# Attention beside a mixture of experts: token blocks loaded by four, and scatters spread over steps

### Which function is being tuned?

```python
xn = layernorm(x)
# attention
q, k, v = split(xn @ W_qkv + b_qkv)                    # 16 heads of 8
s = q @ k.T / sqrt(8) + rel_bias[clip(i - j, -128, 128) + 128]
attn = softmax(s) @ v @ W_out + b_out
# experts, DFF = 256
topv, topi = top_k(xn @ Wg.T, 2); w = softmax(topv)
h = silu(xn @ W1[e].T + b1[e]) * (xn @ W2[e].T + b2[e])
ffn = sum over the two e of w_e * (h @ W3[e].T + b3[e])
out = x + attn + ffn
```

### What does the change do?

The token blocks of four expert tiles are loaded by one set of five DMAs, in place of five for each tile, into a buffer of two such sets. The expert number is read once for both weight loads, and the ring of W3 has eight places in place of four. The rows of the output bias are loaded once, and a matrix with a 2 in the rows of the tile's expert picks them, in place of a load for each tile. The 32 scatters are issued in nine steps of GpSimd's program, and its additions to the second half of V behind them, where all stood ahead of the first step. The six casts of the far bias go from GpSimd to ScalarE, and GpSimd's clearing of `v_aug` waits for the first eight normalised tiles.

```diff
--- before.py
+++ after.py
@@ -87,12 +87,17 @@
 TURN = {(ITERS - 2, 3): 0, (ITERS - 2, 4): 1, (ITERS - 1, 6): 2}
 PROJECT = {(ITERS - 1, 3): 0, (ITERS - 1, 4): 1, (ITERS - 1, 7): 2}
 ADD = {(ITERS - 1, 5): 0, (ITERS - 1, 6): 1}
+SCATTER = {(0, 5): (0, range(0, 6)), (0, 6): (0, range(6, 9)), (0, 7): (0, range(9, 12)), (1, 0): (0, range(12, 16)),
+           (1, 1): (1, range(0, 3)), (1, 2): (1, range(3, 6)), (1, 3): (1, range(6, 9)), (1, 4): (1, range(9, 12)),
+           (1, 5): (1, range(12, 16))}
 V_GROUP = PAIRS
 DRAIN = 2
 RING = 4
 X_SLOTS = ETILES
 XCOLS = D + 2
-METAS = GROUPS
+GROUP = 4
+METAS = 3 * GROUP
+W3S = 2 * RING
 
 assert GROUPS % RING == 0 and HALVES == 2
 assert MOE_FIRST + ETILES + DRAIN < ITERS * GROUPS - PAIRS
@@ -176,8 +181,10 @@
         wqkv_sb = sb("wqkv_sb", [P, 3 * D])
         wg_sb = sb("wg_sb", [P, EXPERTS])
         w12_ring = sb("w12_ring", [P, RING, GV])
-        w3_ring = sb("w3_ring", [P, RING, FT, D])
-        b3_ring = sb("b3_ring", [P, RING, D], BF16)
+        w3_ring = sb("w3_ring", [P, W3S, FT, D])
+        b3_rows = sb("b3_rows", [P, D], BF16)
+        hot_cols = sb("hot_cols", [P, ETILES, 32], BF16)
+        own = sb("own", [P, EXPERTS])
         bqk_sb = sb("bqk_sb", [P, 2])
         bv_sb = sb("bv_sb", [P, D])
         bo_sb = sb("bo_sb", [P, D])
@@ -190,7 +197,6 @@
         iota = const_f[:, 3 * P + HEADS:]
         before = sb("before", [P, P], BF16)
         ones = sb("ones", [P, P], BF16)
-        twos = sb("twos", [P, P], BF16)
         k_aug = sb("k_aug", [P, HG, SEQ], BF16)
         q_aug = sb("q_aug", [P, HG, SEQ], BF16)
         v_aug = sb("v_aug", [P, TILES, VCOLS])
@@ -235,9 +241,9 @@
         b123_sb = sb("b123_sb", [EXPERTS, BIASES])
         b3_r = sb("b3_r", [EXPERTS, D])
         b3_p = sb("b3_p", [EXPERTS, PARTS, D], BF16)
-        diag = sb("diag", [EXPERTS, 2, EXPERTS])
-        range_e = sb("range_e", [EXPERTS, 2])
-        tile_hot = sb("tile_hot", [EXPERTS, 2, ETILES])
+        diag = sb("diag", [P, 2, EXPERTS])
+        range_e = sb("range_e", [P, 2])
+        tile_hot = sb("tile_hot", [P, 2, ETILES])
         absmax = sb("absmax", [P, 2, NCH])
         sq2 = sb("sq2", [P, 2])
         okc = sb("okc", [HEADS, 8])
@@ -252,13 +258,12 @@
         o_norm = room[:, 0:TOK].rearrange("p (k b r) -> p k b r", k=NCH, r=32)
         oT = room[:, TOK:2 * TOK]
         at = 2 * TOK
-        xtok = room[:, at:at + RING * D].rearrange("p (r d) -> p r d", r=RING)
-        at += RING * D
+        xtok = room[:, at:at + 2 * GROUP * D].rearrange("p (r d) -> p r d", r=2)
+        at += 2 * GROUP * D
         xT = room[:, at:at + 2 * P].rearrange("p (r d) -> p r d", r=2)
         at += 2 * P
         tanh_g = room[:, at:at + 2 * DFF].rearrange("p (r d) -> p r d", r=2)
-        at += 2 * DFF
-        gated = room[:, at:at + 2 * DFF].rearrange("p (r d) -> p r d", r=2)
+        gated = sb("gated", [P, 2, DFF])
 
         qk_r = probs[:, 0:2, :].rearrange("p n (s t) -> p n s t", s=2)
         const_sb = probs[0:1, 2, 0:SEQ // 2].bitcast(BF16)
@@ -286,7 +291,7 @@
 
         ld_x = [sem(f"ld_x{i}") for i in range(NCH)]
         ld_wqkv, ld_bqk, ld_bv, ld_bo, ld_rel = sem("ld_wqkv"), sem("ld_bqk"), sem("ld_bv"), sem("ld_bo"), sem("ld_rel")
-        ld_wg, ld_b123, ld_wo = sem("ld_wg"), sem("ld_b123"), sem("ld_wo")
+        ld_wg, ld_b3, ld_b123, ld_wo = sem("ld_wg"), sem("ld_b3"), sem("ld_b123"), sem("ld_wo")
         ld_toep, ld_toep_rest = sem("ld_toep"), sem("ld_toep_rest")
 
         pool_chain, dve_chain = sem("pool_chain"), sem("dve_chain")
@@ -325,7 +330,7 @@
         scores_ready, near_added, probs_ready = sem("scores_ready"), sem("near_added"), sem("probs_ready")
         pv_done, pv_saved, o_rcp_ready, o_normed = sem("pv_done"), sem("pv_saved"), sem("o_rcp_ready"), sem("o_normed")
 
-        tok_loaded = [sem(f"tok_loaded{i}") for i in range(RING)]
+        tok_loaded = [sem(f"tok_loaded{i}") for i in range(2)]
         w3_loaded = [sem(f"w3_loaded{i}") for i in range(RING)]
         w12_loaded = [sem(f"w12_loaded{i}") for i in range(RING)]
         tile_turned, gv_ready, tanh_ready = sem("tile_turned"), sem("gv_ready"), sem("tanh_ready")
@@ -463,6 +468,9 @@
                 sp.dma_start(sum_view[:, CT * n:CT * (n + 1), :], x_sb[:, CT * n:CT * (n + 1), :]).then_inc(sum_stored, 16)
             for hg in range(1, NHG):
                 load_toep(hg * HG, (hg + 1) * HG, ld_toep_rest)
+            sp.wait_ge(b3_stored, 16)
+            sp.wait_ge(b3_clear, 1)
+            sp.dma_start(b3_rows[0:PARTS * EXPERTS, :], b3_dram.rearrange("a e f -> (a e) f")).then_inc(ld_b3, 16)
 
             def next_rows(it, g):
 
@@ -476,57 +484,50 @@
                     load_k(it + 1, 1)
                     load_q(it + 1, 1)
 
-            def load_tokens(m, r):
-
-                rows = xslot_dram[ds(m * P, P), :]
-                if going(m, METAS):
-
-                    sp.wait_ge(summed, 16 * (m - METAS + 1))
-                sp.dma_start(meta[:, m % METAS, :], rows[:, D:XCOLS]).then_inc(tok_loaded[r], 16)
+            def load_tokens(n):
+
+                tiles = range(n * GROUP, min((n + 1) * GROUP, ETILES))
+                rows, done = xslot_dram[tiles[0] * P:(tiles[-1] + 1) * P, :], tok_loaded[n % 2]
+                if n >= 2:
+
+                    sp.wait_ge(tile_turned, (n - 1) * GROUP)
                 for b in range(P // 32):
-                    sp.dma_start(xtok[32 * b:32 * (b + 1), r, :].rearrange("j (a i) -> j a i", i=32),
-                                 rows[:, 32 * b:32 * (b + 1)].rearrange("(a j) i -> j a i", j=32)).then_inc(tok_loaded[r], 16)
+                    sp.dma_start(xtok[32 * b:32 * (b + 1), n % 2, 0:len(tiles) * D].rearrange("j (a i) -> j a i", i=32),
+                                 rows[:, 32 * b:32 * (b + 1)].rearrange("(a j) i -> j a i", j=32)).then_inc(done, 16)
+                if n >= METAS // GROUP:
+
+                    sp.wait_ge(summed, 16 * (tiles[0] - METAS + GROUP))
+                sp.dma_start(meta[:, tiles[0] % METAS:tiles[0] % METAS + len(tiles), :],
+                             rows[:, D:XCOLS].rearrange("(t p) c -> p t c", p=P)).then_inc(done, 16)
 
             def load_weights(m, r):
 
                 e = sp.value_load(expert_i[0:1, ds(m, 1)], min_val=0, max_val=EXPERTS - 1)
                 sp.dma_start(w12_ring[:, r, :], w12_t[ds(e, 1), :, :].rearrange("e p f -> (e p) f")).then_inc(w12_loaded[r], 16)
-
-            def load_output_weights(m, r):
-
-                e = sp.value_load(expert_i[0:1, ds(m, 1)], min_val=0, max_val=EXPERTS - 1)
-                if going(m, RING):
-
-                    sp.wait_ge(y_done, m - RING + 1)
-                sp.dma_start(w3_ring[:, r, :, :], w3_t[:, ds(e, 1), :, :].rearrange("p e f d -> p (e f) d")).then_inc(w3_loaded[r], 16)
-                sp.dma_start(b3_ring[0:PARTS, r, :], b3_dram[:, ds(e, 1), :].rearrange("a e d -> a (e d)")).then_inc(w3_loaded[r], 16)
+                if going(m, W3S):
+
+                    sp.wait_ge(y_done, m - W3S + 1)
+                sp.dma_start(w3_ring[:, m % W3S, :, :], w3_t[:, ds(e, 1), :, :].rearrange("p e f d -> p (e f) d")).then_inc(w3_loaded[r], 16)
 
             def step(it, g):
                 m = tile_of(it, g)
                 if isinstance(m, int) and m == -3:
 
                     sp.wait_ge(experts_ready, 1)
-                    sp.wait_ge(b3_stored, 16)
-                    sp.wait_ge(b3_clear, 1)
                     for r in range(RING - 1):
                         load_weights(r, r)
                 if isinstance(m, int) and m == -2:
 
                     sp.wait_ge(scattered, 16 * TOPK * TILES)
-                    for r in range(RING - 1):
-                        load_tokens(r, r)
+                    load_tokens(0)
+                if m >= 1 and m % GROUP == 1 and m // GROUP + 1 <= (ETILES - 1) // GROUP:
+                    load_tokens(m // GROUP + 1)
                 if going(m, 1 - RING):
-                    if going(m, 1):
-
-                        sp.wait_ge(tile_turned, m)
-                    if not isinstance(m, int) or m >= 0:
-                        load_tokens(m + RING - 1, buffer_of(g, 1 - RING, RING))
+                    if m >= 0:
                         if going(m, 1):
 
                             sp.wait_ge(gv_ready, m)
                         load_weights(m + RING - 1, buffer_of(g, 1 - RING, RING))
-                if going(m, -1):
-                    load_output_weights(m + 1, buffer_of(g, -1, RING))
                 if it < ITERS - 1:
                     next_rows(it, g)
 
@@ -574,13 +575,8 @@
             pool.tensor_copy(fardelta[:, 3:3 + PARTS], fardelta_b[:]).then_inc(delta_ready, 1)
             pool.memset(onec[:], 1.0).then_inc(ones_ready, 1)
             pool.memset(ones[:], 1.0).then_inc(ones_ready, 1)
-            pool.memset(twos[:], 2.0).then_inc(ones_ready, 1)
-
-            pool.wait_ge(delta_ready, 2)
-            for r in range(PARTS):
```

(58 more changed lines are left out.)

### What does the profiler show before the change?

One profiled execution on the slowest core, in us unless ns is written; L12 is line 12 of the kernel. 1 busy time (PEld: TensorE's weight loads), 2 busy tenths in 40 slices (PEclk: granted clock), 3 DMA queues, 4 the chain that ended last, 5 costly groups with the idle time before them and its releaser, 6 DMA issues.

```text
span 457.2 us, 13776 instructions
## 1 busy us (share of the span) xinstructions
PE 360.8 (79%) x5363; PEld 179.0 (39%) x5363; DVE 244.4 (53%) x653; ACT 299.1 (65%) x524; POOL 222.7 (49%) x267
## 2 busy tenths in 40 slices
PE   5788999700999996967878679695895968969996
PEld 5456333200322453533434335252452525534424
DVE  8897867501248454832558316483164832739084
ACT  1366989600899995756757558476493865839882
POOL 8546517677000275455645547456275545736100
PEclk9789999955799997989989889799797988979999
DMA  6467996311024253444444534444444444453311
GB/s 149 98 175 203 204 296 172 103 52 36 2 76 107 36 114 85 93 109 90 114 93 100 115 77 110 92 101 103 89 103 102 94 114 99 86 125 84 99 45 48
DMA packets 78451, 47.92 MB, mean 105 GB/s; under 512 B 33724, under 2 KB 72828, under 8 KB 78369
## 3 DMA queue, kind: packets, MB, share of 16 engines
q1 hardware_dynamic: 70833, 41.68, 36.3%
q0 software_dynamic: 6640, 4.69, 7.3%
q10 hardware_dynamic: 912, 0.66, 0.7%
HBM read 34.17 MB, written 13.02 MB: 103 GB/s over the span
## 4 chain that ended last, share of the span: by engine, by line
SPq 29%; PE 28%; DVE 12%; issue 10%; POOL 7%; ACT 7%; DMA 6%; ACTq 0%; DVEq 0%; POOLq 0%
SPq L487 11%; PE ps L1395 10%; PE ps L1318 8%; POOL xslot_dram L653 7%; ACT probs L794 6%; DMA b_ring<-b_dram 3%; SPq L492 3%; DVE ps L969 3%; DVE xn_row L857 3%; PE ps L1342 3%; DMA k_aug<-far_dram 2%; SPq L405 2%; SPq L501 2%; SPq L497 2%; SPq L493 2%
## 5 line engine op out<-in xcount | busy, mean ns | idle before, releaser
L794 ACT ACTIVATE probs<-ps 128x512 f32<-128x512 f32 x384 | 203.6, 607 | 101.3 <-DVE ps L969 95.9
L1395 PE MATMUL ps<-q_aug,k_aug 128*32 128x512 bf16 x2048 | 169.8, 405 | 47.7 <-ACT probs L794 26.2
L1318 PE MATMUL ps<-probs,v_aug 128*32 128x512 f32 x1024 | 141.5, 630 | 0.7 <-ACT probs L794 0.7
L1395 PEld LDWEIGHTS ps<-q_aug,k_aug 128*32 128x32 bf16 x2048 | 52.7, 100 | 166.9 <-ACT probs L794 72.5
L969 DVE SCALAR_TENSOR_TENSOR ps<-ps,ndelta,toep 128x256 f32<-128x256 f32 (+2 forms) x160 | 74.6, 514 | 43.4 <-PE ps L1395 42.3
L969 DVE SCALAR_TENSOR_TENSOR ps<-ps,toep 128x384 f32<-128x384 f32 (+2 forms) x160 | 65.2, 453 | 49.8 <-PE ps L1395 48.8
L798 ACT ACTIVATE probs<-ps 128x1024 f32<-128x1024 f32 x64 | 63.6, 1026 | 25.8 <-PE ps L1395 25.7
L665 POOL DMA_INDIRECT sum_dram<-ytok,meta x39 | 61.9, 1586 | 36.8 <-DVE ytok L1109 27.1
L681 POOL TENSOR_TENSOR room<-room,gv_sb 128x256 f32<-128x256 f32 x39 | 28.8, 738 | 81.9 <-ACT room L802 81.9
L1356 PE MATMUL ps<-w_ring,hid 128*32 128x128 f32 x624 | 27.6, 301 | 34.3 <-DMA b_ring<-b_dram 34.2
L1342 PE MATMUL ps<-room,w_ring 128*32 128x128 f32 x1248 | 44.4, 287 | 0.0
(11 more groups left out here) (139 smaller groups left out, 239.5 us busy)
## 6 DMA issues: line engine op xcount, KB each, us to landing
w_ring<-in_w_t SPq DMA_DIRECT2D x39, 256.0 KB, 2.7
w_ring<-in_w_t SPq DMA_DIRECT2D x39, 128.0 KB
q_aug<-parts_dram SPq DMA_DIRECT2D x144, 32.0 KB
k_aug<-parts_dram SPq DMA_DIRECT2D x48, 96.0 KB
toep<-ext_dram SPq DMA_DIRECT2D x4, 768.0 KB, 4.0
parts_dram<-room SPq DMA_DIRECT2D x8, 384.0 KB, 3.2
xslot_dram<-free_row SPq DMA_DIRECT2D x1, 2535.0 KB, 15.1
room<-xslot_dram SPq DMA_DIRECT2D x156, 16.0 KB, 1.9
```

Source lines behind the costliest of these rows:

```text
L794: act.activation(p[:, j2 * CHUNK:(j2 + 1) * CHUNK], ps[:, 2 * (h % 2) + j2, :], ACT.Exp, scale=QSCALE).then_inc(probs_ready, 1)
L1318: last = mm(ps[32 * h:32 * h + VROW, PV_BANKS[c], :], v_aug[:, b * BLOCKS + j, at:at + VROW], probs[:, (g % 2) * HG + h, j2 * CHUNK:(j2 + ...
L1395: last = mm(ps[strip:strip + 32, 2 * (h % 2) + j2, :], k_aug[:, h, j * P + strip:j * P + strip + 32], q_aug[:, h, c * CHUNK:(c + 1) * CHUN ...
```

### How fast was the old version?

| | before |
|---|---|
| time, median of 3 (lowest to highest) | 458.93 us (457.34 to 460.04) |
| profiled execution, time and span | 459.01 us, span 457.2 us |
| busy: PE, DVE, ACT, POOL | 360.8, 244.4, 299.1, 222.7 us |
| chain that ended last, by engine | SPq 29%, PE 28%, DVE 12%, issue 10%, POOL 7%, ACT 7%, DMA 6% |
| chain, costliest lines | SPq L487 11%, PE L1395 10%, PE L1318 8%, POOL L653 7% |
| POOL L653, the scatter of rows | x32, 30.9 us busy, 966 ns each |
| ACT in 150 to 420 us | 512-column exponentials 130.0 us, 1024-column ones 40.3 us, tanh 16.3 us |
| POOL in 150 to 420 us, mean of one | scatter-add 1587 ns, three products 738, 729 and 731 ns |
| DVE L857, second eight tiles | 3.70 us from 22.89 us |
| POOL L582, six casts | 5.82 us from 9.35 us |
| SPq L405, nine issues of Q rows | 3.09 us from 280.33 us |
| granted TensorE clock by stretch | 0.67 in 100 to 130 us, 1.00 in 130 to 150 us, 0.87 to 0.94 in 180 to 420 us |
| DMA share by stretch | 1.00 in 40 to 74 us, 0.42 to 0.50 in 180 to 420 us |

### Did it help?

New time over old: 0.765, so faster.

| | before | after |
|---|---|---|
| time, median (lowest to highest) | 459.24 us (457.34 to 460.04) | 350.54 us (349.18 to 354.38) |
| ratio after / before, 95% interval | | 0.765 (0.759 to 0.772) |
| span of the profiled execution | 457.2 us | 347.4 us |

A forecast was written before the change was run, and what follows sets the result against it. The prediction took SyncE's queue in steps 18 to 56, and GpSimd's 32 scatters before that, to bound the kernel. Gains of 69 us (tiles), 23 (stall) and 2 (first normalised tiles) sum to 94, giving 365 us, range 350 to 385.

The forecast's parts named there:

- The forecast pace after: Expert tiles, steps 18 to 56: from 6.87 to about 5.05 us a step, 69 us less over 38 steps.
- the queue's work for a tile: SyncE's issues per expert tile, K and Q rows included: cut to some 3.8 us a step, less than ScalarE's 4.67.
- ScalarE would set the new pace: Expert tiles: ScalarE's 4.67 us a step and the exchange with DVE and PE set the pace, about 5.05 us.
- Larger loads: Token loads on SyncE's queue, each bringing four tiles: estimated at 0.95 us for each of the four large ones.
- The forecast's way to a slower kernel: Four-tile token loads occupy SyncE's queue over four times as long, steps 7.2 us, scatters delay GpSimd: 470 us; slower 0.02.
- The stall in front: Before the expert tiles: PE's 25.6 us wait behind GpSimd's 32 scatters nearly all goes, 23 us less.
- the prologue: First eight normalised tiles: about 4 us in place of 8.53, partly given back by ScalarE's six casts, 2 us less.
- likeliest miss: Expert tiles: a smaller gain, with GpSimd's 3.8 us a step and its chained scatter-adds as the next limit.

### Why was the prediction right, and where a term was off?

**The main cause is SyncE's issue time in the stage of the expert tiles.** Before, each of 39 expert tiles cost at least 5.24 us of SyncE's program (five token loads, two weight loads, a bias load, two reads of the expert number), as where nothing lasted longer than usual:

```profile
207.55 0.33 SPq L485 DMA_DIRECT2D meta<-xslot_dram  x1
...
212.80 0.33 SPq L485 DMA_DIRECT2D meta<-xslot_dram  x1
...
218.04 0.33 SPq L485 DMA_DIRECT2D meta<-xslot_dram  x1
```

The K and Q loads of an iteration took about 10 us more over eight tiles, 1.25 each; and token issues that lasted up to 1.9 us in place of the usual 0.43 added 0.35 us a tile (151 of them took 78.6 us, where 65.2 would be usual). The sum is 6.84 us, and the tiles came every 6.87 us. From 150 to 420 us the queue waited for other engines for 3.0 us in all. The forecast took 5.59 us from one tile, which held one longer issue (0.71 us in place of 0.36). What makes some issues long no run shows; that part could come from the transfers.

Only the part of the change for the queue, put into the kernel before, took the time from 459 to 387.7 us and the tiles to 4.94 us each. Two more runs, of one execution each, tell the time of the issuing engine from that of the transfers: four register reads more for each tile, with no DMA added, slowed the tiles of the new kernel from 4.92 to 6.12 us (350.5 to 400.5 us), and the same bytes in the same pieces, but by five issues for each tile instead of five for four tiles, slowed them to 5.91 us (386.4 us). The Trainium skill, page Perfetto Trace Analysis, section What "DMA-bound" means, names this as a case of its own: the issuing engine's sequencer track is solid DMA slices, and that window is descriptor generation, not data movement. The trace of the kernel before agrees in part: the DMA share was only 0.42 to 0.50 from 180 to 420 us, while the queue hardly waited, but the DMA slices filled only 3.4 of the 5.59 us of that tile, and reads of registers and the steps between instructions the rest.

**The forecast pace after was 5.05 us; it is 4.90.** The forecast put the queue's work for a tile at 3.8 us (the trace gives 3.6) and let the limit pass from the queue to the engines behind it, and so it did. Neighbours that found their loads ready were already 4.86 us apart in the old trace, and this was a better estimate than 5.05 us, for which the forecast gave no sum: 38 tiles gained 74.7 us and not 69. That ScalarE would set the new pace, as it said, the trace doesn't bear out (see the last paragraph of this part). Larger loads were put at 0.95 us an issue; they took 2.02 / 4 = 0.51 us, against 1.86 / 4 = 0.47 for loads a quarter as large. That can hardly have shown in the time, since the queue was below the limit either way. The forecast's way to a slower kernel, a load for four tiles that occupies the queue over four times as long, fails on the same number.

**The stall in front went as forecast.** All 32 scatters stood ahead of GpSimd's first normalisation, VectorE waited for that normalisation, and PE stood still for 25.6 us. The forecast was 23 us less between the first scores and the first expert tile; it is 26.9 us. The spread of the scatters alone took the span from 457.2 to 430.8 us, and the scatters, still 1.27 us apart, hid behind the steps. They left the pace of the tiles alone (6.95 us). With the stall gone the clock was granted in full (1.00) from 40 to 150 us, and fell to 0.93 and 0.91 within the stage of the tiles, where PE waited for loads. With only the queue's part changed it was the other way round: the stall of 27.3 us stood in front, and the clock of the tile stage was 1.00. With four register reads more for each tile it fell from 1.00 to 0.93. So the low clock came with the waits for the queue and not from the stall; the queue's own time accounts for the pace without it.

**The mis-sized term is the prologue: 2 us forecast, 8.2 us measured.** The forecast had the first eight normalised tiles go from 8.53 to about 4 us, and ScalarE's casts give some of it back. They took 2.14 us, and ScalarE gave little back: its casts ran from 8.97 to 11.56 us, and its first copy behind them started at 11.46 us (records overlap a little), against 13.30 us before. With only the casts and the clearing changed, the kernel took 450.1 us against 457.1 (0.9815 of its time), and the first scores came at 35.4 us in place of 43.6 (42.3 and 42.9 us in the two other runs that left the casts and the clearing as they were).

The cause is that GpSimd and VectorE worked at the same time. With the casts kept on GpSimd but held until the tiles were normalised, VectorE took the same 2.14 us, GpSimd's casts 2.75 us in place of 5.82, and the scores came 5.2 us earlier. The other 3.0 us were lost there because GpSimd's clearing, now behind the casts, met VectorE's next `tensor_scalar`, which took 2.88 us in place of 0.17. The time fell by only 3.0 us in that run (454.1 us). The Trainium skill, page SBUF — State Buffer, section Who interferes with whom, says that a `tensor_scalar` or a cast on VectorE can, where its operands allow it, run in a mode that takes the port pair it shares with GpSimd, and that whoever issues first holds the pair for the whole instruction, while the other is blocked. The traces agree: in the kernel before the eight `tensor_scalar` took 0.41 to 2.56 us each beside GpSimd's work, the last one 2.43 us beside a clearing of 2.37, and 0.34 to 0.35 us each in the kernel after. The same section of the Trainium skill goes on that VectorE's instructions with at most one input in SBUF, outside such modes, don't contend, and the trace agrees there too: eight `bn_stats` took 1.63 us beside GpSimd's clearing in the kernel after. Some of the overlap is left in the new kernel: the second eight tiles still take 3.75 us beside two subtractions on GpSimd, 3.70 before.

In sum 94 us were forecast and 108.7 measured (459.24 to 350.54 us), only 0.5 us inside the range of 350 to 385 us, and one of the four executions took 349.18 us. That the time fell within the range is in part luck. All three terms came out larger than forecast, the prologue by 6, the tiles by 6 and the stall by 4 us.

**What bounds the kernel now isn't settled.** From 180 to 300 us PE is recorded busy for 117.9 of 120 us and ACT for 109.5. The chain that ended last runs mostly through GpSimd and its scatter-adds from 125 to 217 us (those that it waits for take 4.2 to 5.7 us from issue to landing, each waiting for the one before), and from 222 to 304 us through PE's program alone, with most products 4.81 to 4.86 us apart; ScalarE has about 1 us of the chain from 122 to 304 us. The forecast had named ScalarE for the new pace and GpSimd's scatter-adds as its likeliest miss. All of them lie near the 4.90 us of a step, and no run took them apart.

### What carries over to other kernels?

Add up the program of the engine that issues the DMAs as one would for a compute engine: issues and register reads, per step, with all users of the queue. Where the sum equals the measured pace of the steps (here 6.84 against 6.87 us, long issues included), fewer and larger issues are worth their full time, until the next engine's sum is reached, and steps that already run at that next pace can be found in the old trace. And look for fire-and-forget work (scatters, clears, casts) that stands in program order ahead of something another engine waits for, or that runs beside a VectorE stretch that sets the start: moving it was worth 35 us here. After the move, look at what it now runs beside: work that was held back by one wait met the next operation of VectorE and gave 3 us of the gain back.

### What did the runs show of the hardware?

- Issues of four times as many 128-byte pieces took SyncE 0.51 us in place of 0.47.
- A read of one number into a register of SyncE took 0.55 us in all, more than a usual DMA issue of 0.30 to 0.47 us. The Trainium skill, page DMA: Bandwidth & Descriptors, section Latency and other measured facts, puts the floor of a `tensor_load` at about 600 ns; the trace's TENSOR_LOAD took 0.27 us in the run with four more reads, and 0.55 us with the register work around it, so the measurement lies below that floor.
- Some issues of token loads took up to 1.88 us, where 0.43 us was usual.
- GpSimd and VectorE slowed each other to 8.53 us (eight fp32 `tensor_scalar`, 2.14 us alone) and 5.82 us (six casts on 16 partitions, 2.75 us alone). A `tensor_scalar` on 128x8 took 2.88 us beside GpSimd's clearing of 2.31 us, and 0.17 us without it.
